# The row-maximum products of an attention stage: from pairs on half the array's rows to one head at a time on all of them

## The diff under test

The eight "m" products of a unit are ordered head by head, one at each step, after that step's scores, in place of two at every second step. Each contracts all 128 rows (high and low part of the query) with the key of both halves; before, each contracted 64 rows, head 0 in the upper and head 1 in the lower half. In keyed units "k" now stands between the first and the second "m". The columns of `rowmax` keep their meaning.

```diff
-                return q + m[0:2] + k + out + m[2:]
+                return q + m[0:1] + k + m[1:2] + out + m[2:]
...
-                    qt, h = divmod(s, 2)
+                    h, qt = divmod(s, TPS)
...
-                    mm = nc.tensor.matmul(out[:, :], q_split[p % Q_SLOTS][half[h], h, qt * P:(qt + 1) * P], k_hi[kv][half[h], :],
+                    mm = nc.tensor.matmul(out[:, :], q_split[p % Q_SLOTS][:, h, qt * P:(qt + 1) * P], k_hi[kv][:, :],
                                           start=True, stop=True)
...
-                    col = TPS * (s % 2) + s // 2
-                    ins = nc.vector.tensor_reduce(rowmax[p % 2][:, col:col + 1], src[:, :], AX.X, ALU.max)
+                    ins = nc.vector.tensor_reduce(rowmax[p % 2][:, s:s + 1], src[:, :], AX.X, ALU.max)
...
-                return {("turn", 0): 2, ("q", 0): 0, ("k", 0): 1}.get((use[0], use[2]), use[2] // 2 * 2)
+                return {("turn", 0): 2, ("q", 0): 0, ("k", 0): 1}.get((use[0], use[2]), use[2])
```

## The computation

```python
q = (x @ Wq).reshape(B, L, H, DH)          # B, L, H, DH = 4, 512, 16, 64
k = (x @ Wk).reshape(B, L, KV, DH)         # KV = 4
v = (x @ Wv).reshape(B, L, KV, DH)
...
q = q * cos + _rotate_half(q) * sin
k = k * cos + _rotate_half(k) * sin
qg = q.reshape(B, L, KV, G, DH)
scale = DH ** (-0.5)
attn = jnp.einsum('bqkgd,bskd->bkgqs', qg, k) * scale
attn = jax.nn.softmax(attn, axis=-1)
out = jnp.einsum('bkgqs,bskd->bqkgd', attn, v).reshape(B, L, H * DH)
return out @ Wo
```

## Where the time went without the edit

| | |
|---|---|
| time, median of 3 (lowest to highest) | 2324.97 us (2321.46 to 2326.8) |
| profiled execution, its own time | 2337.6 us |
| its span | 2335.9 us |
| this stage in the span | about 40 to 590 us |
| from 300 to 400 us: busy PE / DVE / ACT / POOL | 87.35 / 66.33 / 47.66 / 76.70 us |
| same stretch, granted TensorE clock | 0.95 of full speed |

### Profiler output for the unedited kernel

How to read it: one execution, slowest core, us unless ns; L and a number is a source line. 1 busy time by engine, 2 the same in 40 slices (tenths; PEclk the granted TensorE clock), 3 DMA queues, 4 the chain that set the end, 5 groups by cost and what they waited for, 6 DMA issues and landing times. The chain is left out here.

```text
span 2335.9 us, 30293 instructions
## 1 busy us (share of the span) xinstructions
PE 1823.6 (78%) x8948; PEld 871.4 (37%) x8962; DVE 1657.4 (71%) x3703; ACT 1045.8 (45%) x2043; POOL 900.9 (39%) x739
## 2 busy tenths in 40 slices
PE   4888888888374999569987955998656888839997
PEld 2333333333161334323334422335412333427775
DVE  4666666675555884279964767882378999879998
ACT  2444444454232565018871002662156666335552
POOL 3777777776202222210000131221105666534443
PEclk7999999999585998669997977997677888859997
DMA  3101111110004110141100013110011000020000
GB/s 98 33 23 30 28 27 25 32 27 5 28 1 133 42 43 10 56 135 36 43 10 0 1 49 123 43 36 2 20 27 28 0 0 0 0 92 1 0 0 19
DMA packets 80091, 76.27 MB, mean 33 GB/s; under 512 B 24066, under 2 KB 68612, under 8 KB 79332
## 3 DMA queue, kind: packets, MB, share of 16 engines
q1 hardware_dynamic: 79972, 74.81, 11.0%
HBM read 36.49 MB, written 19.92 MB: 24 GB/s over the span
## 5 line engine op out<-in xcount | busy, mean ns | idle before, releaser
L538 PE MATMUL bank<-stg_k_st,stg_q_st 48*128 48x512 bf16 (+3 forms) x768 | 172.7, 350 | 51.4 <-PEq L266 46.4
L2192 ACT ACTIVATE l0a_core_probs<-bank 128x512 f32<-128x512 f32 x256 | 147.0, 597 | 115.6 <-PE bank L2110 114.1
L2033 DVE TENSOR_REDUCE l0a_core_rowmax<-bank 128x1 f32<-128x512 f32 x256 | 163.9, 683 | 46.0 <-PE bank L2010 43.5
L1503 POOL TENSOR_TENSOR l3scan_hc<-l3scan_state,l3scan_c_sb 128x512 f32<-128x512 f32 x128 | 162.1, 1269 | 84.4 <-DVE l3scan_state L1485 76.5
L554 PE MATMUL bank<-stg_q_st,stg_k_st 64*128 64x512 bf16 (+3 forms) x768 | 166.7, 336 | 26.6 <-ACT l1a_core_probs L610 7.6
L1443 PE MATMUL bank<-l3scan_hc,ident 128*128 128x512 f32 x256 | 155.6, 700 | 29.5 <-DVE l3m_zs L1495 21.0
L591 DVE TENSOR_REDUCE l1f_core_rowmax<-bank 128x1 f32<-128x512 f32 x256 | 154.3, 670 | 11.1 <-PE bank L538 11.1
L2109 PE MATMUL bank<-l0a_core_q_split,l0a_core_k_hi 128*128 128x512 f32 x256 | 141.4, 552 | 23.0 <-ACT l0a_core_probs L2192 22.1
L610 ACT ACTIVATE l1f_core_probs<-bank 128x512 f32<-128x512 f32 x256 | 137.9, 601 | 45.5 <-PE bank L554 42.3
L2237 POOL TENSOR_TENSOR l0a_core_total<-l0a_core_total,l0a_core_probs 128x1024 f32<-128x1024 f32 x64 | 151.1, 2361 | 11.9 <-POOL l0a_core_k_lo L2094 2.7
L1485 DVE TENSOR_TENSOR_SCAN l3scan_state<-l3scan_decay,bank 128x512 f32<-128x512 f32 x128 | 153.9, 1207 | 1.5 <-ACT l3scan_decay L1465 1.5
(11 more groups left out here) (494 smaller groups left out, 4170.8 us busy)
## 6 DMA issues: line engine op xcount, KB each, us to landing
l0a_core_q_t<-l0a_core_q_t SPq DMA_DIRECT2D x128, 64.0 KB, 2.0
l3g_w<-in_l3f_w SPq DMA_DIRECT2D x18, 256.0 KB, 5.6
l0a_core_k_t<-l0a_core_k_t SPq DMA_DIRECT2D x64, 64.0 KB, 2.0
stg_q_st<-l1a_q_scr SPq DMA_DIRECT2D x32, 96.0 KB, 2.5
stg_k_st<-l1a_k_scr SPq DMA_DIRECT2D x32, 96.0 KB, 2.5
stg_q_st<-l1f_q_scr SPq DMA_DIRECT2D x32, 96.0 KB, 2.5
stg_k_st<-l1f_k_scr SPq DMA_DIRECT2D x32, 96.0 KB, 2.5
stg_q_st<-l2a_q_scr SPq DMA_DIRECT2D x32, 96.0 KB, 2.5
```

The lines of the kernel that those rows point to most:

```text
L538: nc.tensor.matmul(bank_of["m", n][:, 0:keys_to(qt)], q_st[g][half(r), j, qt * P:(qt + 1) * P], k_st[g][half(r), j, 0:keys_to(qt)], start= ...
L1503: nc.gpsimd.tensor_tensor(hc[n % HC_RING][:, :], state[n % RING][:, :], c_sb[n % RING][:, :], ALU.mult).then_inc(hc_done, 1)
L2033: ins = nc.vector.tensor_reduce(rowmax[p % 2][:, col:col + 1], src[:, :], AX.X, ALU.max)
L2192: nc.scalar.activation(probs[p % 2][:, kt, h, :], e_bank[(p + s + (s >= SUM_AT)) % 2][:, :], ACT.Exp, scale=scale).then_inc(exp_done, 1)
```

## Timing with the edit

The kernel now needs 0.62% less time.

The kernel after takes 2308.64 us (median of 8 runs, 2304.34 to 2319.51), the kernel before 2323.74 us (8 runs beside them, 2319.9 to 2332.25). The ratio is 0.9938 with a 95% interval of 0.9915 to 0.9961: 15 us faster.

A forecast was written before the change was run, and what follows sets the result against it. TensorE was taken to bound units without keys and GpSimd the keyed ones, in turns. 8 us from TensorE plus 5 us from GpSimd made 13 us less: 2312 us, 2298 to 2327 us in 8 of 10 cases.

The forecast's parts named there:

- The first term: In the 16 units TensorE paces, two full-height products replace each half-row pair, 0.13 us less, four a unit: 8 us.
- The second term: In keyed units the key leaves VectorE 0.64 us sooner, 16 times, for GpSimd's chain: 10 us at most, 5 counted.
- the smaller burst of products behind the sums: One product instead of a pair between the sums and the next scores helps GpSimd's loop; counted inside the 5 us.
- The other side: In TensorE's units, exposed full-height loads or a broken stream add 0.24 us a pair: 15 us, 2340 us; slower 0.14.

## Afterwards

### Why the prediction was right in its time and wrong in one of its two reasons

The forecast was 2312 us, with 2298 to 2327 us as its range; measured were 2308.6 us, 15 us less than before. It had two terms, 8 us from TensorE and 5 us from GpSimd. Both belong to a loop in which two kinds of unit take turns, here cut at ScalarE's copies of the softmax sums: a short one of about 14 us, in which TensorE sets the pace, and a long one of about 18 us, in which GpSimd does.

**The first term held.** The forecast read that a pair of half-row products costs TensorE about 0.61 us because its weight loads are not hidden, and that two full-height products cost 0.48. With full height alone, in the old order of pairs, the kernel became 7.1 us faster, and the unit that TensorE bounds went from 14.38 to 13.90 us at full clock, the 0.5 us that were forecast. With half-row products issued singly in the new order, each left gaps of 0.37 and 0.24 us in the weight loads, as a pair did, and the kernel took 2370 us. The Trainium skill, page "TensorEngine Tiling (Array Packing)", section Tiling Modes, states that a change of tiling mode drains TensorE. These gaps around the half-row products, and none around a full-height one between two score products, agree with that.

**The second term failed.** The forecast gave 5 us to GpSimd's chain, since the key leaves VectorE with one reduction ahead of it instead of two. The key's DMA swap did move up, to 2.57 us after the query's swap (2.99 before). But the unit that GpSimd bounds did not get shorter: 18.26 us, against 18.0 to 18.1 before where the clock fell early in it too. The reason is in the traces: the query's own swap now leaves only 3.78 us ahead of the copy of the sums that opens this unit (4.40 before). Counted from that copy, GpSimd begins the key's chain 2.67 to 2.79 us into the unit in 10 of 13 units, against 2.45 to 2.57 before, also in 10 of 13. From there to the next sums it takes about 15.5 us in both kernels where the clock does not fall behind the totals, so the smaller burst of products behind the sums, which the forecast counted in, brought nothing either. What the key's place does is done in TensorE's unit: with the key behind two maximum products again, one at each step, that unit took 14.53 us in place of 13.91, as the key then waits for the PSUM bank that the query holds, and the whole gain was gone (2325.7 us, against 2326.8 for the kernel before beside it). The key's place only pays back what spreading the products would have cost: the old order of pairs, at full height, had 13.90 us as well.

**What stood in its place, and was not forecast, is the clock.** In every long unit TensorE waits for GpSimd twice: early, for the low parts of the queries, and at the end, for the summed exponentials (the totals). The granted clock falls to its lower level behind one of them or the other. A fall behind the second runs on into TensorE's short unit: in the profiled run of before, 6 of 13 short units took 15.2 to 16.5 us. A fall in the early part lies where GpSimd sets the pace. TensorE then reaches the totals later, waits at most 1.4 us for them in place of 2.4 to 2.9, and the clock did not fall a second time in any of the 29 long units with an early fall, in the profiles of before, of after and of three variants (full height alone, the key put back, the early wait filled); of the other 31 it fell behind the totals in 25. In the kernel after, 10 of 12 long units fell early, and only one of 13 short units was stretched (14.45 us); in the kernel before, and with full height alone, 5 of 12 fell early. So the shorter waits for the totals (13.3 us in all against 27.0, from 100 to 550 us) follow from the early falls. What came ahead of the falls is a longer early wait: 1.22 us for the low parts and, one product later, 1.34 for ScalarE's exponentials, against 0.53 and 1.23 before.

Two timed runs show that this counts. A product of no use put into the first wait of the new kernel moved the falls back behind the totals and took the gain away (2325.3 us, 0.9996 of before in place of 0.9938). Products of no use put into the second wait, with full-height pairs in the old order, cleared the short units of falls, and the kernel went from 0.9972 of before (2317.3 us) to 0.9921 (2310.3 us). The Trainium skill, page "TensorE: Matmul & The Clock Gate", section on HAM oscillation, describes a loop whose waits let the clock fall in each pass, so that the next products start slow. The falls seen here agree with that in kind: 0.51 of full speed from 331 to 338 us, right behind a wait of 2.85 us. They differ in that the clock did not fall there in each pass, but in 6 of 12.

So the main cause is double: full height takes 0.47 us from each short unit that TensorE bounds (about 7 of the 15 us, by the run with that alone), and the other 8 us or so go with the falls of the clock leaving those units: with full height alone, 5 of 13 of them still took 14.4 to 14.8 us, and the long unit ahead of each 18.7 to 19.0. That the forecast's 13 us came near the measured 15 is luck: the term that it missed was about as large as the one that it had wrong.

**The other side** that was named, weight loads staying exposed, did not come: a full-height maximum product between two score products costs 0.24 us like them.

**What stays open:** each kernel has one profile, so the counts of falls are of one execution each; their share rests on the timed runs above. A longer filling of the late wait in the old half-row kernel cleared the falls from its TensorE units too (all 13 took 14.4 us) but brought no gain, at 2328.7 us. Its long units with an early fall grew to 18.6 us or more, which points to a fill that was too long; no shorter fill was run on half-row products. Why the clock falls early in 10 of 12 long units of the new kernel and in only 5 with full height alone is not shown either: there the early wait for the low parts was already 1.05 us, against 1.22 in the new kernel.

### What to carry to other kernels

Running two half-row products side by side is not free where their neighbours use the full height: here the pair cost 0.61 us where two full-height products take 0.48, since its weight loads show. When a loop alternates between a stretch bound by TensorE and one bound by another engine, look at the granted clock of each stretch by itself: where the clock fell just ahead of TensorE's stretch, that stretch took up to 2.2 us longer (16.54 us in place of 14.38), and it may help to have the idle time earlier or to fill it with products of no use. Fill only what the wait leaves free: a longer fill, on half-row products, brought nothing. In a ring of banks, count which earlier use an operation waits for; one place in the order was worth 0.6 us a pass.

### What the runs showed of the hardware that was not expected

- The clock fell without any single long wait: in the kernel after it fell at 314.5 us behind waits of 1.22 and 1.34 us, and once, at 381 us, a wait of 2.57 us brought no fall.
- Extra work on the busiest engine made the kernel faster (0.9972 to 0.9921 of the kernel before) or slower by far more than its own length (2308.6 to 2325.3 us for some 15 products that cost about 0.1 us each where the clock still fell early).
- A single half-row product costs as much as two that run together: the same gaps in the weight loads, about 0.37 and 0.24 us.
